# A graph network on one core: more tiles of gathered rows fetched row by row, some of them from ScalarE's queue

## The chip, the core and the metric

The kernel runs on one core of a Trainium2 chip. A core has five engines, each with its own list of instructions: TensorE (PE, matmul), VectorE (DVE), ScalarE (ACT), GpSimd (POOL) and SyncE (SP), which here only issues DMAs. The metric is the device time of one execution in microseconds (us), as the median of several runs. The engines wait for each other by semaphores; a DMA is issued by an engine, is carried out by the core's 16 DMA engines, and raises a semaphore when it has landed.

## What is computed

12,500 nodes with 96 channels, 412,500 edges (`src`, `dst`) sorted by `dst`. Each of two networks is added to its input and normalized; the edges come into it three times:

```python
# first network: two convolutions with the same edge term e
e = relu(edge_weight1 @ W_l0 + b_l0) @ W_l1 + b_l1
agg = segment_sum(relu(x[src] + e), dst)          # conv 0, on x
h = relu(relu((x + agg) @ W00 + b00) @ W01 + b01) # then conv 1 in the same way, on h
x = layernorm(x + h)
# second network
node_feat = mlp(x, W_node, ...)                   # relu, batch norm over all nodes
edge_feat = mlp(edge_attr_4, W_edge, ...)
message = mlp(concat([x[row], x[col], edge_feat]), W_msg, ...)
x = layernorm(x + segment_sum(message, col) + node_feat)
```

What costs time is `x[src]`: for each of 412,500 edges a row of 96 floats (384 bytes) must come from a table in HBM, three times, each time from another table (`x_rows`, `h_rows`, `p_rows`).

## The kernel before

**Passes, rounds, slabs, chunks.** There are three passes over the edges: `conv0`, `conv1` and `last`. A pass is a loop of 31 rounds `k` (`ITERS`). A round handles `V` = 4 slabs `j`, a slab 26 tiles of 128 edges, so 104 tiles a round. Work goes by chunks `q` of 4 tiles (the last chunk of a slab has 2): 7 a slab, 28 a round (`Q`). Slab `j` has a buffer `got[j]` (early_got and conv_got in the profile) for its gathered rows, and an index tile `idx[j]`; its edge features (`row`, conv_row) alternate between two buffers. A round's buffer is filled again for the next round as soon as the additions have read it.

**What a chunk is.** TensorE makes the edge term's hidden layer (`hidden`), ScalarE its relu (`relu_hidden`, L642), TensorE the edge term itself into `ps["pre"]` (`pre`, L1402). VectorE adds the gathered rows there (`add_gathered`, L727). This addition waits for the product and for all rows of its four tiles, and it is the place where the gathers meet the computation. Then ScalarE makes the message (`relu_message`, L668) and its second bf16 part (`second_part`, L681), VectorE the third (L686) and the one-hot matrix (L1478), and TensorE sums messages per node (`segment`, L692). `staged()` writes each engine's list: in a round it runs over the chunks, and for chunk `q` calls each stage of the engine's plan with a lag, so that a stage with lag 1 handles chunk `q - 1` there; the first round is written out, the others are a loop.

**How the rows come.** GpSimd issues an indirect DMA for each tile (`gather`, L285): 128 indices, 128 rows. It does so for 103 of the 104 tiles of a round. Before each chunk's gathers it waits until the additions of the same chunk of the round before are done (`add`). From round `NEAR` on (in the other passes from the start) it waits twice more in a chunk (`close`): for the segment sums up to some 4 chunks back and the products up to 1 chunk back, so that it does not run further ahead of the computation than that. One tile, tile 15 of slab 3 (`HAND`), comes without GpSimd: SP loads 16 places at a time into its registers (`fetch_rows`, L612, shown as TENSOR_LOAD) and issues 16 DMAs of one row each (L616), 128 rows in three groups, at slabs 1, 2 and 3 of the round. The places of a round's tile are loaded from `hand_at` (L591), a list made by the preparation from `hand_c` (L360, a list of 3968 single words) and written by `store_hand_places` (L596).

**What else SP does in a round.** For each slab: the index tile two slabs ahead (`next_idx`, L282), and the edge features (`load_rows`, L578, in the second pass also L584), after waiting for the computation to leave their buffers; in the first pass also a piece of the edge weights (L1316) and three stores of it, split for the later passes (L1323); in the last pass also `w_q`. After the last round of a pass the node layers remain; in the later rounds, stages of them stand beside the edge work (`side`).

Of the kernel before, what the change touches and what calls it, by code (L numbers as in the profile page):

```python
# [20 lines left out]
I32 = mybir.dt.int32  # L21
U8 = mybir.dt.uint8
# [5 lines left out]
T = 26  # L28
# [6 lines left out]
U = 2  # L35
LEAD = 2
EARLY = 2
# [52 lines left out]
def opening(k):  # L90

    return isinstance(k, int) and k == 0
# [31 lines left out]

def staged(eng, iters, width, plan, ahead=None, start=None, side=()):
# [24 lines left out]
    phases(eng, iters, iters if start is None else start, body)  # L150
# [15 lines left out]
def gnn_kernel(nc, a, out):  # L166
# [18 lines left out]
    PIECE = COLS // ITERS  # L185
    assert STEPS % UN == 0 and COLS % ITERS == 0 and S <= P and N < NPAD and C + R <= P

    ctx = ExitStack()
    with ctx:
# [32 lines left out]
        fits = sb("fits", [1, 1], I32)  # L222
        hand_i = [sb(f"hand_i{h}", [1, P], I32) for h in range(len(HAND))]
        ident = sb("ident", [P, P])
        node_row = sb("node_row", [P, P])
# [233 lines left out]
        def edge_pass(name, table, y=None, split_edges=False, stats=False, last=False):  # L459
# [12 lines left out]
            with ExitStack() as st:  # L472
# [79 lines left out]
                if split_edges:  # L552
                    base_bank, count_bank = ps["e"][0][:, 0:S], ps["e"][0][:, S:S + 4]
                    hand_banks = [ps["e"][0][0:ITERS, 4 + (h + 1) * P:4 + (h + 2) * P] for h in range(len(HAND))]
                iota = ps["own"][0][:, CH * C:CH * C + P]
# [6 lines left out]

                NEAR = 3

# [7 lines left out]

                def load_rows(sp, r, slab):

                    src, n = (ea_parts, 3 * D + 1) if last else (w_parts, 4)
                    at = bass.ds(slab * (T * P), T * P)
                    for i in range(3):
                        sp.dma_start(row[r][AT + i * n:AT + (i + 1) * n, :], src[:, at]).then_inc(s[f"row{r}"], 16)  # L578
                    if last:
                        sp.dma_start(row[r][KE:KE + 1, :], near[bass.ds(slab, 1), :]).then_inc(s[f"row{r}"], 16)  # L580
                    if stats:
                        for i in range(3):
                            n = 3 * D + 1
                            sp.dma_start(srow[r][i * n:(i + 1) * n, :], ea_parts[:, at]).then_inc(s[f"srow{r}"], 16)  # L584
                ROWS = 16 * (4 if last else 3)
# [15 lines left out]
                def fetch_rows(sp, k, j, final):  # L601

                    for (slab, t, _), h, lo, hi in hand_rows(HANDS, j):
# [6 lines left out]
                        for at in range(lo, hi, BATCH):  # L610
# [7 lines left out]
                        if hi == P and not final:  # L618
                            load_hand(sp, h, k + 1)
# [618 lines left out]
                def sync_windows(sp):  # L1238
                    def free(sem, k, j):

                        if not opening(k) or j >= U:
                            sp.wait_ge(s[sem], Q * k + NC_ * (j - U + 1))
                            sp.nop(nofuse=True)

                    def landed(k, j):

                        sp.wait_ge(s["add"], Q * (k - 1) + NC_ * (j + 1))
                        sp.nop(nofuse=True)

                    def slab_idx(k, j):  # L1250
                        if not opening(k):
                            landed(k, j)
                        load_idx(sp, j, k * V + j)

                    def next_idx(k, j, final):

                        if j + LEAD < V:
                            if not opening(k):
                                slab_idx(k, j + LEAD)
                        elif not final:  # L1260
                            slab_idx(k + 1, j + LEAD - V)
                        elif not last:
                            landed(k + 1, j + LEAD - V)
                            load_slab_idx(sp, idx[j + LEAD - V], j + LEAD - V, following[f"idx{j + LEAD - V}"])

                    def slab_rows(k, j):
                        r = j % U
                        free("hid", k, j)
                        if stats:
                            free("f", k, j)  # L1270
                        load_rows(sp, r, k * V + j)
                        if last:
                            free("pre", k, j)
                            _, firsts = nc.values_load_multi_w_load_instructions(
                                head_i[0:1, bass.ds((k * V + j) * NC_, NC_)], engines=(mybir.EngineType.SP,), min_val=0, max_val=N - R,
                                skip_runtime_bounds_check_because="head_i is clamped where it is made")
                            for c, h in enumerate(firsts):
                                sp.dma_start(w_q[r][C:C + R, c * C:(c + 1) * C], q_rows[bass.ds(h, R), :]).then_inc(s[f"q{r}"], 16)

                    if not split_edges:  # L1280
                        for j in range(V - LEAD, V):
                            load_idx(sp, j, j)
                        for h in range(HANDS):
                            load_hand(sp, h, 0)

                    def body(k, late, final=False):
                        if split_edges:
                            load_piece(sp, k)
                            if opening(k):
                                sp.wait_ge(s["wout"], 48)  # L1290
                        for j in range(V):
                            if late and last and j % U == 0:
                                load_features(sp, (k - START) * PAIRS + j // U)
                            next_idx(k, j, final)
                            slab_rows(k, j)
                            if split_edges and opening(k) and j == 0:
                                store_hand_places(sp)
                                for h in range(HANDS):
                                    load_hand(sp, h, 0)
# [129 lines left out]

                def scalar_windows(act):  # L1430
                    plan = [(0, lambda k, q: relu_hidden(act, q, q % 2, Q * k + q, left(k, q)))]
                    if stats:
# [8 lines left out]
                    staged(act, ITERS, Q, plan, ahead=(lambda k: copy_piece(act, k)) if split_edges else None,  # L1441
                           start=START, side=node_stages(act))

# [74 lines left out]
                def sync_general(sp):  # L1518
# [12 lines left out]
                    def body(k):  # L1531
                        if not opening(k):
                            sp.wait_ge(s["slab"], k)
                            sp.nop(nofuse=True)
                        load_slab_idx(sp, idx[0], k, s["gidx"])
                        load_rows(sp, 0, k)
                    if split_edges:
                        for j in range(V):
# [484 lines left out]
```

## Time and profile before

| | |
|---|---|
| median of 3 runs | 12119.26 us (12096.9 to 12119.43) |
| the profiled execution | 12112.23 us |
| its span, first to last instruction | 12110.4 us |
| mean granted TensorE clock, as a share of full speed | 0.666 |
| busy: TensorE, GpSimd, VectorE, ScalarE | 79%, 75%, 62%, 40% |

Times in views are of this one execution, counted from the start of the span. The views that follow are: the page (totals of the whole run and the costliest groups of instructions), the instructions of a line with what they waited for, the timeline of an engine, the waits of a stretch, and the transfers of the DMA queues. "DMA" with an engine's name and q (SPq) means issuing. "issue" is idle time for which the profile shows no cause.

### The profile page before, as it was taken

The page shows a single profiled execution, that of the slowest core. Times are in us where ns is not written, and L with a number is a line of the kernel's source. Part 1 is how long each engine was busy: PE and PEld are TensorE (multiplying, and loading weights), DVE is VectorE, ACT ScalarE, POOL GpSimd, SP SyncE. Part 2 cuts the span into 40 slices and gives each one's busy share as a digit, 9 for nine tenths or more (in the row PEclk, how much of TensorE's full clock was granted, in tenths as well). Part 3 has the DMA queues.
Part 4 walks back from the last instruction along what each step waited for, and adds up shares of the span by engine and source line. Part 5 has one row for each costly group of instructions (what it writes and reads, how often), then busy time and mean ns, then how long its engine had stood idle before and what let it go on. Part 6 is the DMA issues. An engine that isn't in the chain of part 4 may idle for free. (4 is left out here: it accounts for less than half of the span.)

```text
span 12110.4 us, 188044 instructions
## 1 busy us (share of the span) xinstructions
PE 9520.4 (79%) x34165; PEld 6798.5 (56%) x34165; DVE 7488.7 (62%) x15606; ACT 4881.3 (40%) x11020; POOL 9083.4 (75%) x9632
## 2 busy tenths in 40 slices
PE   6777777777777788899999999977777777777777
PEld 4555555555555555566666666655555555555555
DVE  6444444444444555566666666667777777777777
ACT  3333333333333334444444444444444444444444
POOL 7777777777777777777777777767777777777776
PEclk9999999999999655555555555555555555555555
DMA  4222222222222222222222222222222222222222
GB/s 99 47 48 48 50 48 48 49 48 48 50 48 48 67 52 51 52 57 55 57 56 56 57 56 57 55 52 53 51 53 54 53 54 53 53 54 53 54 53 56
DMA packets 606364, 651.29 MB, mean 54 GB/s; under 512 B 437658, under 2 KB 438263, under 8 KB 604808
## 3 DMA queue, kind: packets, MB, share of 16 engines
q0 software_dynamic: 306528, 471.44, 18.7%
q1 hardware_dynamic: 247204, 144.39, 5.1%
q10 hardware_dynamic: 51712, 27.54, 0.9%
q14 instruction: 873, 7.15, 0.2%
q8 instruction: 47, 0.77, 0.0%
HBM read 604.75 MB, written 39.45 MB: 53 GB/s over the span
## 5 line engine op out<-in xcount | busy, mean ns | idle before, releaser
L1402 PE MATMUL ps_pre<-w_e,conv_hid 97*128 97x96 f32 x12896 | 3272.2, 433 | 1155.4 <-DVE conv_part L686 1141.4
L1402 PEld LDWEIGHTS ps_pre<-w_e,conv_hid 97*128 97x128 f32 x12896 | 2878.6, 327 | 1901.5 <-issue 1304.2
L1402 PE MATMUL ps_pre<-last_w_q,last_hid 128*128 128x96 f32 x6448 | 1627.6, 432 | 1107.0 <-issue 508.1
L1402 PEld LDWEIGHTS ps_pre<-last_w_q,last_hid 128*128 128x128 f32 x6448 | 1440.7, 327 | 1495.2 <-issue 788.1
L668 ACT ACTIVATE conv_part<-ps_pre 128x384 bf16<-128x384 f32 x1736 | 817.3, 471 | 3525.5 <-DVE ps_pre L727 3511.1
L285 POOL DMA_INDIRECT early_got<-p_rows,early_idx x1612 | 1525.6, 946 | 514.7 <-issue 443.0
L285 POOL DMA_INDIRECT early_got<-h_rows,early_idx x1612 | 1524.9, 946 | 511.9 <-issue 473.8
L692 PE MATMUL ps_win<-conv_part,conv_hot 128*112 128x288 bf16 x6448 | 1907.1, 446 | 1.5 <-DVE conv_part L686 1.4
L285 POOL DMA_INDIRECT early_got<-in_x_rows,early_idx x1612 | 1527.3, 947 | 493.8 <-issue 441.6
L285 POOL DMA_INDIRECT last_got<-p_rows,early_idx x1581 | 1496.2, 946 | 482.0 <-issue 422.9
L285 POOL DMA_INDIRECT conv_got<-h_rows,early_idx x1581 | 1494.3, 945 | 481.9 <-issue 442.9
L285 POOL DMA_INDIRECT conv_got<-in_x_rows,early_idx x1581 | 1494.2, 945 | 482.0 <-issue 419.5
L727 DVE TENSOR_TENSOR ps_pre<-ps_pre,early_got 128x384 f32<-128x384 f32 x1302 | 698.6, 537 | 1642.4 <-DMA early_got<-in_x_rows,early_idx 717.8
L727 DVE TENSOR_TENSOR ps_pre<-ps_pre,conv_got 128x384 f32<-128x384 f32 x868 | 465.8, 537 | 1463.4 <-DMA conv_got<-in_x_rows,early_idx 929.8
L692 PEld LDWEIGHTS ps_win<-conv_part,conv_hot 128*112 128x112 bf16 x6448 | 1293.6, 215 | 79.2 <-DVE conv_part L686 3.4
L642 ACT ACTIVATE conv_hid<-ps_hid 96x512 f32<-96x512 f32 x1736 | 970.8, 559 | 785.0 <-PE ps_hid L629 598.8
L629 PE MATMUL ps_hid<-conv_row,w_hid 12*96 12x512 bf16 x1736 | 1088.1, 627 | 67.9 <-issue 29.1
L1478 DVE TENSOR_TENSOR conv_hot<-ps_own,rel 128x448 bf16<-128x448 f32 x1736 | 1012.2, 583 | 35.6 <-PE ps_win L692 22.7
L681 ACT CAST conv_part<-ps_pre 128x384 bf16<-128x384 f32 x1736 | 789.5, 455 | 596.8 <-DVE ps_pre L675 581.2
L692 PE MATMUL ps_win<-last_part,last_hot 128*112 128x291 bf16 x3224 | 964.0, 450 | 1.3 <-DVE last_part L686 1.2
L686 DVE TENSOR_TENSOR conv_part<-ps_pre,conv_part 128x384 bf16<-128x384 f32 x1736 | 905.1, 521 | 60.7 <-issue 53.0
L681 ACT CAST last_part<-ps_pre 128x384 bf16<-128x384 f32 x868 | 398.6, 459 | 1324.6 <-DVE ps_pre L675 1324.6
(259 smaller groups left out, 10743.0 us busy)
## 6 DMA issues: line engine op xcount, KB each, us to landing
conv_got<-in_x_rows SPq DMA_DIRECT2D x3968, 0.4 KB
conv_got<-h_rows SPq DMA_DIRECT2D x3968, 0.4 KB
last_got<-p_rows SPq DMA_DIRECT2D x3968, 0.4 KB
conv_row<-ea_parts SPq DMA_DIRECT2D x372, 84.5 KB
last_row<-ea_parts SPq DMA_DIRECT2D x372, 84.5 KB
early_got<-in_x_rows,early_idx POOLq DMA_INDIRECT x1612
early_got<-h_rows,early_idx POOLq DMA_INDIRECT x1612, 2.5
early_got<-p_rows,early_idx POOLq DMA_INDIRECT x1612
```

Source lines behind the costliest of these rows:

```text
L285: gp.indirect_dma_start(to[:, t * C:(t + 1) * C], None, table, bass.IndirectOffsetOnAxis(index[:, t:t + 1], 0)).then_inc(sem, 16)
L629: pe.matmul(ps["hid"][0][0:HC, 0:nt * P], w_hid[:], row[r][AT:AT + K, t0 * P:(t0 + nt) * P], start=True, stop=True).then_inc(s["hid"], 1)
L642: act.activation(hid[b][0:C, 0:nt * P], ps["hid"][0][0:C, 0:nt * P], ACT.Relu).then_inc(s["rhid"], 1)
L668: act.activation(part_of(q, 0, nt)[:, :, 0:C], m3, ACT.Relu).then_inc(s["part0"], 1)
L681: act.copy(part_of(q, 1, nt)[:, :, 0:C], tiles_of(ps["pre"][b], nt, C)).then_inc(s["part1"], 1)
L686: v.tensor_tensor(part_of(q, 2, nt)[:, :, 0:C], tiles_of(ps["pre"][b], nt, C), part_of(q, 1, nt)[:, :, 0:C], ALU.subtract).then_inc(s["par ...
L692: return pe.matmul(bank[0:W, 0:3 * M].rearrange("p (i c) -> p i c", i=3), hot_b[:, t * W:(t + 1) * W], parts, start=start, stop=stop)
L727: v.tensor_tensor(at, at, got[j][:, t0 * C:(t0 + nt) * C], ALU.add).then_inc(s["add"], 1)
L1402: mm = pe.matmul(ps["pre"][q % 2][:, t * C:(t + 1) * C], hid[q % 2][0:P if last else C1, t * P:(t + 1) * P], w_q[j % U][:, c * C:(c + 1) * ...
L1478: v.tensor_tensor(hot[q % 2][:, 0:nt * W].rearrange("p (t w) -> p t w", w=W), iota[:, 0:W].unsqueeze(1).to_broadcast([P, nt, W]), rel[:, b ...
```

## The change

`HAND` names three tiles in place of one: tile 23 of slab 3, tile 23 of slab 2, and tile 15 of slab 2. `HAND_OF` says how many of them come by rows: three in the first pass, two in the second, one in the last. SP brings the first two whole and 32 rows of the third; the other 96 rows of the third, in the first pass alone, come by ScalarE, four at each of 24 chunks: eight chunks at the end of the round before, sixteen of the round. So that ScalarE's queue can do so, `staged` gets a last round written out (`final`).

The loads of index tiles and edge features move from SP to ScalarE's plan, each after the last chunk of a slab (`next_rows` with lag 1, `next_idx` with lag 2, `next_srows` with lag 3). `near_products` keeps the loads of `w_q` of the last pass on SP. `store_hand_places`, now of three lists, stands first on SP in the first pass; ScalarE waits for it (`hand_kept`) and brings 32 rows before its first chunk. The preparation loads three lists `hand_c`. GpSimd's closer waits begin in round 6 of the first pass (`NEAR`).

The diff, cut to its core:

```diff
-LEAD = 2
-HAND = [(V - 1, 15, ((1, 0, 48), (2, 48, 96), (3, 96, P)))]
-HAND_OF = {"conv0": 1, "conv1": 1, "last": 1}
+ACT_ROWS = (32, P)
+HAND = [(V - 1, 23, ((1, 0, 32), (2, 32, 96), (3, 96, P))), (2, 23, ((0, 0, 64), (1, 64, P))), (2, 15, ((0, 0, ACT_ROWS[0]),))]
+ACT_FROM, ACT_UNTIL, ACT_AT_ONCE = 20, 16, 4
+HAND_OF = {"conv0": 3, "conv1": 2, "last": 1}
...
+def act_rows(q):
+
+    turns = [*range(ACT_FROM, Q), *range(ACT_UNTIL)]
+    if q not in turns:
+        return range(0)
+    lo = ACT_ROWS[0] + ACT_AT_ONCE * turns.index(q)
+    return range(min(lo, ACT_ROWS[1]), min(lo + ACT_AT_ONCE, ACT_ROWS[1]))
...
-                NEAR = 3
+                NEAR = 6
...
                 def sync_windows(sp):
...
+                    if split_edges:
+                        store_hand_places(sp)
+                    for h in range(HANDS):
+                        load_hand(sp, h, 0)
 
                     def body(k, late, final=False):
                         if split_edges:
                             load_piece(sp, k)
-                            if opening(k):
-                                sp.wait_ge(s["wout"], 48)
                         for j in range(V):
                             if late and last and j % U == 0:
                                 load_features(sp, (k - START) * PAIRS + j // U)
-                            next_idx(k, j, final)
-                            slab_rows(k, j)
-                            if split_edges and opening(k) and j == 0:
-                                store_hand_places(sp)
-                                for h in range(HANDS):
-                                    load_hand(sp, h, 0)
+                            if last:
+                                near_products(k, j)
                             fetch_rows(sp, k, j, final)
...
                 def scalar_windows(act):
...
+                        if q == ACT_FROM:
+                            act.wait_ge(s["act_idx"], 16 * (k + 1))
+                            act.nop(nofuse=True)
+                            if not opening(k):
+                                act.wait_ge(s["add"], Q * (k - 1) + NC_ * slab_a + tile_a // CH + 1)
+                            act.nop(nofuse=True)
+                        for p in rows:
+                            if (p - ACT_ROWS[0]) % BATCH == 0:
+                                _, places_a[:] = nc.values_load_multi_w_load_instructions(
...
+                            act.dma_start(to[p:p + 1, 4 * tile_a * C:4 * tile_a * C + ROW_B],
...
+                    def next_rows(k, q):
+
+                        j, c, _, _ = chunk(q)
+                        if c == NC_ - 1 and not (closing(k) and j + U >= V):
+                            act.wait_ge(s["hid"], Q * k + q + 1)
+                            act.nop(nofuse=True)
+                            load_rows(act, j % U, k * V + j + U)
...
+                    def next_idx(k, q):
...
+                        act.wait_ge(s["add"], Q * k + q + 1)
+                        act.nop(nofuse=True)
+                        if not closing(k):
+                            load_idx(act, j, (k + 1) * V + j)
...
+                    if HANDS == len(HAND):
+                        act.wait_ge(s["hand_kept"], 16 * (len(HAND) + 2))
+                        act.nop(nofuse=True)
+                        load_places(0)
+                        for q in range(ACT_FROM, Q):
+                            bring_rows(0, q)
...
-                    plan += [(2, lambda k, q: second_part(act, q, q % 2, Q * k + q)), (1, message)]
+                    plan += [(2, lambda k, q: second_part(act, q, q % 2, Q * k + q)), (1, message), (1, next_rows), (2, next_idx)]
+                    if HANDS == len(HAND):
+                        plan += [(0, next_places)]
+                    if stats:
+                        plan += [(3, next_srows)]
```

SP in the loop of the first pass, before, from the last batch at slab 1 on: a batch is one TENSOR_LOAD (16 places) and 16 rows (conv_got<-in_x_rows).

```order
L612 TENSOR_LOAD hand_i
L616 DMA conv_got<-in_x_rows 1x384 x16
L1247 REGISTER_ALU
L282 ISA [waits conv0_add]
L282 DMA early_idx<-in_src_t 128x26
L578 REGISTER_ALU [waits conv0_hid]
L578 DMA conv_row<-w_parts 4x3328 x3
L612 TENSOR_LOAD hand_i [waits conv0_hand_idx0,conv0_add]
L616 DMA conv_got<-in_x_rows 1x384 x16
```

Between the rows of one slab and those of the next stand the load of an index tile and three loads of edge features, with waits for additions (`add`) and hidden layers (`hid`) of the current round.

SP in the loop of the first pass, after, around the last two batches at slab 0.

```order
L635 DMA conv_got<-in_x_rows 1x384 x16
L626 REGISTER_ALU [waits conv0_hand_idx2]
L631 TENSOR_LOAD hand_i [waits conv0_add]
L635 DMA conv_got<-in_x_rows 1x384 x16
L631 TENSOR_LOAD hand_i
L635 DMA conv_got<-in_x_rows 1x384 x16
L610 ISA
L610 DMA hand_i<-hand_at 1x128
L626 REGISTER_ALU [waits conv0_hand_idx0]
L631 TENSOR_LOAD hand_i [waits conv0_add]
L635 DMA conv_got<-in_x_rows 1x384 x16
```

Batch now follows batch, 18 in a round in place of 8; the waits left are for places (`hand_idx`) and for additions of the round before.

ScalarE in the loop of the first pass, before: two chunks, L642 the hidden layer, L681 the second part, L668 the message.

```order
L668 ACTIVATE conv_part<-ps_pre 128x4x96 [waits conv0_seg,conv0_add]
L640 REGISTER_ALU
L642 ACTIVATE conv_hid<-ps_hid 96x512 [waits conv0_pre,conv0_hid]
L681 CAST conv_part<-ps_pre 128x4x96 [waits conv0_rem]
L668 ACTIVATE conv_part<-ps_pre 128x4x96 [waits conv0_seg,conv0_add]
```

The same engine after, around the end of a slab (L687 the message, L661 the hidden layer, L700 the second part, L594 edge features, L1433 a register load, L1436 rows).

```order
L97 REGISTER_ALU [waits conv0_add]
L687 ACTIVATE conv_part<-ps_pre 128x2x96 [waits conv0_seg]
L594 ISA [waits conv0_hid]
L594 DMA conv_row<-w_parts 4x3328 x3
L1433 TENSOR_LOAD act_i
L1436 DMA conv_got<-in_x_rows 1x384 x4
L659 REGISTER_ALU
L661 ACTIVATE conv_hid<-ps_hid 96x512 [waits conv0_pre,conv0_hid]
L700 CAST conv_part<-ps_pre 128x2x96 [waits conv0_rem]
L97 REGISTER_ALU [waits conv0_add]
L687 ACTIVATE conv_part<-ps_pre 128x4x96 [waits conv0_seg]
```

Three loads, a register load and four rows have come between a chunk's message and the next chunk's hidden layer; at most other chunks it is the four rows alone.

## Rows read from the trace of the kernel before

**Rows 1.** The page: busy time and share of each engine; two of six groups of gathers.

```profile
PE 9520.4 (79%) x34165; PEld 6798.5 (56%) x34165; DVE 7488.7 (62%) x15606; ACT 4881.3 (40%) x11020; POOL 9083.4 (75%) x9632
...
L285 POOL DMA_INDIRECT early_got<-in_x_rows,early_idx x1612 | 1527.3, 947 | 493.8 <-issue 441.6
...
L285 POOL DMA_INDIRECT conv_got<-in_x_rows,early_idx x1581 | 1494.2, 945 | 482.0 <-issue 419.5
```

**Rows 2.** Gathers (L285) from 1000 to 2000 us: idle before, who waited (us, times).

```profile
  issue: 211.6, 694
...
  DVE ps_pre L727: 447.6, 173
```

**Rows 3.** GpSimd timeline: start, us, instruction, idle before; first pass, three places.

```profile
2.88 1.14 POOL L285 DMA_INDIRECT early_got<-in_x_rows,early_idx  x1 [2.45 <-DMA early_idx<-in_src_t]
...
135.41 0.95 POOL L285 DMA_INDIRECT early_got<-in_x_rows,early_idx  x1 [0.30 <-issue]
...
3996.76 0.94 POOL L285 DMA_INDIRECT conv_got<-in_x_rows,early_idx  x1 [0.30 <-issue]
```

**Rows 4.** What additions (L727) waited for: 97 to 197, then 297 to 397 us.

```profile
  PE ps_pre L1402: 37.6, 29
...
  DMA conv_got<-in_x_rows,early_idx: 22.8, 8
```

**Rows 5.** SP's timeline from 2000 to 2140 us; repeats are one row (x32).

```profile
2007.79 11.99 SPq L616 DMA_DIRECT2D conv_got<-in_x_rows  x32
...
2020.43 1.60 SPq L1323 DMA_DIRECT2D ea_parts<-conv_e_p  x3
...
2026.06 0.40 SPq L1316 DMA_DIRECT2D conv_e_f<-in_ea_nat  x1
...
2075.68 18.54 SPq L616 DMA_DIRECT2D conv_got<-in_x_rows  x48
...
2103.96 18.35 SPq L616 DMA_DIRECT2D conv_got<-in_x_rows  x48
```

**Rows 6.** SP's register loads (ns min/median/max), 2000 to 2130 us; its quickest rows (timeline).

```profile
L612 SPq TENSOR_LOAD <-hand_i x8: 1135/1229/1252, 2006.5 to 2116.0; - x8
...
2007.79 2.85 SPq L616 DMA_DIRECT2D conv_got<-in_x_rows  x9
```

**Rows 7.** SP's timeline, 0 to 170 us.

```profile
11.48 21.04 SPq L1691 DMA_DIRECT2D ident<-in_ident  x1
...
34.58 23.23 SPq L1691 DMA_DIRECT2D w_msg_e<-in_w_msg_e  x1
...
96.67 18.65 SPq L616 DMA_DIRECT2D conv_got<-in_x_rows  x48
```

**Rows 8.** DMA by queue (packets, MB, share): 26 to 33, then 34 to 56 us.

```profile
q1 hardware_dynamic: 4200, 0.47, 64.9%
...
q1 hardware_dynamic: 64, 0.03, 1.0%
```

**Rows 9.** VectorE's timeline at the last addition of the first pass.

```profile
4000.29 0.37 DVE L727 TENSOR_TENSOR ps_pre<-ps_pre,conv_got 128x192 f32<-128x192 f32 x1 [1.46 <-DMA conv_got<-in_x_rows,early_idx]
```

**Rows 10.** ScalarE's groups, 2000 to 3000 us: message (L668).

```profile
L668 ACT ACTIVATE conv_part<-ps_pre 128x384 bf16<-128x384 f32 (+1 forms) x217 | 102.2, 471 | 486.8 <-DVE ps_pre L727 483.2 <-PE ps_win L692 3.2
```

**Rows 11.** Second pass, 5000 to 6000 us: waits (us, times, longest); row loads (ns).

```profile
DVE ps_pre L727 <- DMA conv_got<-h_rows,early_idx: 88.7, 61, 3.4
...
DVE ps_pre L727 <- DMA early_got<-h_rows,early_idx: 41.2, 36, 2.5
...
L578 SPq DMA_DIRECT2D conv_row<-w_parts x93: 248/256/348, 5019.3 to 5988.5; - x93
...
L584 SPq DMA_DIRECT2D conv_row<-ea_parts x93: 306/317/369, 5020.3 to 5989.6; - x93
```

**Rows 12.** A store of ScalarE (timeline) and SP's rows (ns), 2497 to 2500 us.

```profile
2498.12 0.38 ACTq L864 DMA_DIRECT2D h_rows<-h_out  x1
...
L616 SPq DMA_DIRECT2D conv_got<-in_x_rows x9: 224/225/266, 2497.2 to 2499.8; - x9
```

More of the change, by code:

```diff
@@ L122, in wait, with staged @@
         eng.wait_ge(self.sem, len(self.names) * i + self.names.index(name) + 1)
-def staged(eng, iters, width, plan, ahead=None, start=None, side=()):
+def staged(eng, iters, width, plan, ahead=None, start=None, side=(), final=False):
     parts = V // U
@@ L149, in body @@
                     stage(k - 1, q - lag + width)
-    phases(eng, iters, iters if start is None else start, body)
+    start = iters if start is None else start
+    if final:
+        phases(eng, iters - 1, start, body)
+        body(iters - 1, 2)
+    else:
+        phases(eng, iters, start, body)
     for place, stage in side:
@@ L617, in fetch_rows @@
                                              bytes_of[bass.ds(place, ROW_B)].unsqueeze(0)).then_inc(s[f"hand{h}"], 16)
-                        if hi == P and not final:
+                        if (j, lo, hi) == HAND[h][2][-1] and not final:
                             load_hand(sp, h, k + 1)
@@ L1266, in slab_rows @@
[L1266 to L1278, printed above, removed]
@@ L1280, in sync_windows @@
-                    if not split_edges:
-                        for j in range(V - LEAD, V):
-                            load_idx(sp, j, j)
-                        for h in range(HANDS):
-                            load_hand(sp, h, 0)
+                        _, firsts = nc.values_load_multi_w_load_instructions(
+                            head_i[0:1, bass.ds((k * V + j) * NC_, NC_)], engines=(mybir.EngineType.SP,), min_val=0, max_val=N - R,
+                            skip_runtime_bounds_check_because="head_i is clamped where it is made")
@@ L1430, in scalar_windows, with load_places, bring_rows @@
                 def scalar_windows(act):
+                    slab_a, tile_a, _ = HAND[-1]
+                    places_a = []
+                    def load_places(k):
+                        act.dma_start(act_i[:], hand_at[len(HAND) - 1:len(HAND), bass.ds(k * P, P)]).then_inc(s["act_idx"], 16)
+                    def bring_rows(k, q):
+                        rows = act_rows(q)
+                        if not rows:
+                            return
+                        to = got[slab_a][:].bitcast(U8)
+                        if q == ACT_FROM:
[7 more added lines that the diff above has]
+                                _, places_a[:] = nc.values_load_multi_w_load_instructions(
+                                    act_i[0:1, p:min(p + BATCH, P)], engines=(mybir.EngineType.Activation,), min_val=0, max_val=4 * C * (NPAD - 1),
+                                    skip_runtime_bounds_check_because="src names rows of the table, and the padding its last one")
+                            act.dma_start(to[p:p + 1, 4 * tile_a * C:4 * tile_a * C + ROW_B],
+                                          bytes_of[bass.ds(places_a[(p - ACT_ROWS[0]) % BATCH], ROW_B)].unsqueeze(0)
+                                          ).then_inc(s[f"hand{len(HAND) - 1}"], 16)
@@ new lines, in next_places, with closing @@
+                    def next_places(k, q):
+                        if q < ACT_FROM:
+                            bring_rows(k, q)
+                            if q == ACT_UNTIL and not closing(k):
+                                load_places(k + 1)
+                        elif not closing(k):
+                            bring_rows(k + 1, q)
+                    def closing(k):
+                        return isinstance(k, int) and k == ITERS - 1
+                    def next_rows(k, q):
[4 more added lines that the diff above has]
+                            load_rows(act, j % U, k * V + j + U)
@@ new lines, in next_srows @@
+                    def next_srows(k, q):
+                        j, c, _, _ = chunk(q)
+                        if c == NC_ - 1 and not (closing(k) and j + U >= V):
+                            act.wait_ge(s["f"], Q * k + q + 1)
+                            act.nop(nofuse=True)
+                            load_srows(act, j % U, k * V + j + U)
+                    def next_idx(k, q):
+                        j, c, _, _ = chunk(q)
+                        if c < NC_ - 1:
+                            return
+                        act.wait_ge(s["add"], Q * k + q + 1)
+                        act.nop(nofuse=True)
+                        if not closing(k):
+                            load_idx(act, j, (k + 1) * V + j)
+                        elif not last and j < V - 1:
+                            load_slab_idx(act, idx[j], j, following[f"idx{j}"])
```

51 lines of the change are left out of this document (24 added, 27 removed).

## Prediction

> **What bounds the kernel now.** I read the page first: its busy line and its costliest groups [rows 1]. The reader is to see that none of the engines looks full (TensorE 79%, GpSimd 75%), and that GpSimd has 9579 gathers in six groups of 1612 and 1581, 946 ns each. The page does not say that these are the bound; the view of line 285 does [rows 2]. Its engine stands 694 times for "issue", which is for nothing that the profile shows, 0.30 us each (211.6 / 694), so gathers follow each other every 1.25 us, in a stretch where VectorE waits 448 us of 1000 for what they bring. The timeline shows the same from end to end [rows 3]: the first pass's gathers (1612 + 1581 = 3193) run from 2.88 to 3997.7, which is 3193 x 1.25 = 3991 and 4 us over. The next limit must be looked for in VectorE's additions [rows 4]: at the start they lag behind the gathers, and the 29 in 100 us wait for TensorE alone. That is 3.45 us a chunk, 96.6 us for a round of 28 chunks, against 103 x 1.25 = 128.8 us for a round of gathers. So they catch up, and 200 us later they wait for gathers too. Last I read the queue that the change loads: SP's [rows 5, 6]. In a round of the first pass it brings 128 rows in three stretches and then has long pauses.
>
> **What goes.** A tile that comes by rows needs no gather. First pass: two tiles a round less, 62 gathers x 1.25 = 77.5 us of GpSimd's time. Second pass: 31 x 1.25 = 38.8 us. Last pass: the same 103, no change. If GpSimd stayed the bound everywhere, that would be 116 us.
>
> **What SP has to do in the first pass.** 288 rows in 18 batches, each one register load and 16 rows. From one round's three stretches [rows 5]: 11.99 + 18.54 + 18.35 us, with the register load ahead of each (1.23, [rows 6]) 52.6 us for 8 batches, 6.57 each. 18 x 6.57 = 118.3 us. Beside them SP keeps: three loads of places (from the last row, 2007.79 + 11.99, to the next store 0.65 us, in which one of them stands, about 0.45 each: 1.3), the three stores and what follows them (1.8), the load of a piece (0.5), the way back to the head of the loop (2022.03 to 2026.06, where nothing is waited for: 4.0 with the checks there), and six group heads of 0.15. That is 8.5, so a round of SP takes 126.8 us. A round of gathers now takes 101 x 1.25 = 126.3 us. The two are level, with SP not ahead. In the order on record for the change SP's row batches stand one behind the other, and the waits between them are for additions of the round before, which are long done when SP gets there.
>
> **Why level is not enough.** The additions begin late and must catch up, as they do now. With SP's round at 126.8 they can't: each round needs SP's 288 rows (the last of them for chunk 26), so VectorE makes no more than one round in 126.8 us, not in 96.6. GpSimd runs a round ahead of it until round 6, from which on a gather waits for products and segments a few chunks back (NEAR), and there GpSimd stands still until VectorE is near. Its lead is lost. The first pass then ends by SP's clock: start of its rows + 31 rounds.
>
> **When SP's rows start.** Now its first register load is at 96.67 - 1.23 = 95.4 us [rows 7]. Ahead of it come two more lists of 3968 single words (hand_c). One such list went through in the 7 us from 26 to 33 us, with 4200 packets of that queue [rows 8]; then ScalarE's large load (x_cols) came, and in the next 22 us the queue moved 64 packets, while SP stood 23.23 us at w_msg_e [rows 7]. The new lists begin just ahead of that load and finish behind it. Bounds: nothing (they fit where SP stands anyway) and 42 us (each costs a stand of 21.04 as the first list did). I take 2 x 4.5 = 9 us, the first list's drain without what went ahead of it, as the engines are free behind the large load, and 1.5 us for two more stores and two more loads. So the rows start at 106. ScalarE, which brings 32 rows first, starts the chunks at about 122, with GpSimd's second round due at 132.9 (135.41 less two gathers, [rows 3]): no stall there.
>
> **The first pass.** Chunk 26 of round 0 is added at 106 + 118.3 + 2 (heads and loads) + 2 (landing, an estimate: the last gather ends at 3997.70 and its addition begins 2.6 us on, [rows 3, 9]) = 228.3. Thirty rounds of 126.8 are 3804, the last addition follows 2.5 us on: 4034.8, where now it ends at 4000.7 [rows 9], so +34. With rounds of 126.3, the gathers' own floor, it is +19. I take 126.5 and +25. For SP's round the bounds are 122.8 (batches of 6.35, each row at the pace of the nine that took 2.85 us at best and no stand for fetching: the additions gain 3.5 us a round until round 6, and then go by the gathers: 228.3 - 4 + 6 x 122.8 + 24 x 126.3 + 2.5 = 3995, so -6) and about 129 (ScalarE's rows in SP's way, below): +100. Each us of SP's round over 126.3 costs 30 us.
>
> **ScalarE in the first pass.** Per chunk it gets four rows (4 x 0.33 = 1.3 us), a quarter of a register load (0.3) and a share of the four loads of a slab that SP had (0.2): 1.8 us. It now waits 486.8 us for 217 additions, 2.24 us each [rows 10], and these issues stand just there, behind the message and ahead of the next hidden layer. So they are hidden; a chunk with three loads, a register load and four rows (3.7 us) runs over by 1.5 and the next makes it good. Without that cover it would be 1.8 x 28 = 50 us a round, but the round of additions has 30 us to spare even so. The first chunk of a round may also pay a return to the loop's head, as SP does.
>
> **The second pass.** SP's 256 rows are 16 x 6.57 + 5 = 110 us, under 127.5 of the gathers, so GpSimd stays the bound: -38.8. ScalarE gets seven loads a slab (3 of 256 ns, 3 of 317 ns, one taken as 360, and their checks, about 0.6: 2.7 us for 7 chunks, 0.39 each, [rows 11]). VectorE's waits for gathers there are 88.7 + 41.2 us in 1000, some 8 rounds of 28 chunks, 0.59 each: covered, thinly. If all of it lay on the path, 0.39 x 28 = 11 us a round would eat up the 16 us of cover, and no more. The last pass has the same loads on ScalarE and the same gathers: 0.
>
> **The sum.** 12110.4 + 25 - 38.8 = 12096.6 for the span, with the 1.8 us around it 12098 for the profiled execution, which stands 7 us below the median of the runs: 12105 to compare.
>
> **The rivals.**
> SP a little faster (round below 125.4: batches of 6.5 and a shorter way back): the first pass gives back less than 14 us, 12080 to 12094. For it: the batches of the last stretch shown are 6.53. Against it: 18 batches in a row leave no pause in which fetching could catch up.
> GpSimd the bound throughout: 12119 - 116 = 12003. It needs additions that catch up before round 6, so SP's round near 110. No row says that.
> Cheap register loads: if one cost SP half of what its row shows, 0.6 us, its round would be 18 x 5.94 + 8.5 = 115.4, chunk 26 would come at 217, and the pass end at 217 + 6 x 115.4 + 24 x 126.3 + 2.5 = 3943, -57; in all 12023. The Trainium skill, DMA: Bandwidth & Descriptors, "Latency and other measured facts", gives about 600 ns as the floor of such a load. Here sixteen values take 1135 to 1252 ns [rows 6], so I give this case little.
> Slower: ScalarE's rows hold up SP's. Both go to the same 16 DMA engines, and SP's row takes 225 ns of its queue now. If each of 96 rows costs SP 23 ns or more, a tenth of that, its round passes 129 and the kernel loses 60 us and more: 12180; it is slower from a round of 127.8 on. Against it: ScalarE's store at 2498.12 lies among SP's rows, and these took 224 to 266 ns, median 225 [rows 12].
> ScalarE late in the second pass, when its node work begins: 12150.
>
> **How the numbers follow.** About 0.2% (24 us) is what a measurement of this kernel can tell. Forecast, SP and gathers level (rounds of 125.4 to 127.8): 0.43, within 0.2%. SP faster 0.25, GpSimd the bound 0.06, cheap loads 0.02: faster 0.33. Rows in each other's way 0.20, ScalarE late 0.04: slower 0.24. The range takes in the round's bounds: 12070 to 12180; the two cases near 12010 stay out.
>
> **What would show it.** SP's rows in the first pass without a pause, some 126 us a round; GpSimd's gathers standing once for 50 to 100 us near 132.9 + 5 x 126.3 = 764 us, for TensorE; VectorE's additions waiting for rows that no index names; the first pass's last addition between 4012 and 4035; the second pass's gathers 39 us shorter. It is wrong if SP pauses for additions in most rounds, if the gathers never stand, or if the second pass keeps its length.

## The result: slower, and all of it in the first pass

| | before | after |
|---|---|---|
| median of 11 runs each | 12119.44 us (12096.9 to 12120.83) | 12151.8 us (12143.49 to 12154.7) |
| span of the profiled execution | 12110.4 | 12148.8 |
| last addition of the first pass ends | 4000.7 | 4073.2 |
| from there to the last addition of the second pass | 4013.9 | 3979.5 |
| from there to the last addition of the last pass | 4030.6 | 4030.7 |

The ratio is 1.0029, with an interval of 1.002 to 1.0038. The second pass gained 34 us, the last pass nothing, and the first pass lost 72.5. So the question is the first pass, where GpSimd has 62 gathers fewer.

The page after, busy times and GpSimd's groups of the first two passes (columns as in [rows 1]; the gather is now L301):

```profile
PE 9517.7 (78%) x34167; PEld 6784.8 (56%) x34167; DVE 7515.2 (62%) x15610; ACT 4892.3 (40%) x11020; POOL 9000.3 (74%) x9539
...
L301 POOL DMA_INDIRECT early_got<-in_x_rows,early_idx x1612 | 1528.2, 948 | 640.6 <-issue 452.1
...
L301 POOL DMA_INDIRECT conv_got<-h_rows,early_idx x1550 | 1466.3, 946 | 473.0 <-issue 425.4
L301 POOL DMA_INDIRECT conv_got<-in_x_rows,early_idx x1519 | 1437.0, 946 | 464.1 <-issue 407.9
```

A gather costs what it did, 946 to 948 ns. New is idle time ahead of the gathers of the first pass's first two slabs: 640.6 us where [rows 1] has 493.8.

The timeline of GpSimd after shows where (start, duration, idle before and its end in brackets):

```profile
145.26 0.95 POOL L301 DMA_INDIRECT early_got<-in_x_rows,early_idx  x1 [13.00 <-DMA early_idx<-in_src_t]
...
833.37 0.95 POOL L301 DMA_INDIRECT early_got<-in_x_rows,early_idx  x1 [56.21 <-PE ps_win L711]
...
863.72 0.94 POOL L301 DMA_INDIRECT early_got<-in_x_rows,early_idx  x1 [23.15 <-PE ps_pre L1384]
...
1377.10 0.95 POOL L301 DMA_INDIRECT early_got<-in_x_rows,early_idx  x1 [3.57 <-PE ps_pre L1384]
...
2020.98 0.94 POOL L301 DMA_INDIRECT early_got<-in_x_rows,early_idx  x1 [2.73 <-PE ps_pre L1384]
...
2149.72 0.95 POOL L301 DMA_INDIRECT early_got<-in_x_rows,early_idx  x1 [2.65 <-PE ps_pre L1384]
```

Three kinds of stands are to be seen. At 132 us GpSimd stands 13 us for an index tile, whose load is now ScalarE's; the prediction had no stall there. Once, at 777 us, it stands 56 us, and 23 more at 841, while the closer waits of round 6 let the computation come near; the prediction had 50 to 100 us at 764. The third kind is new: from 990 us on it stands once in a round, 21 times in 24 rounds, 2.4 to 4.9 us each. Less the 0.3 us that stand before any gather, that is 55 us. Each is a wait for a product (PE ps_pre), the closer wait at the third gather of a round's second chunk, for all products of the round before. So a round has 101 x 1.25 + 2.5 = 128.8 us, which happens to be what 103 gathers took before.

SP after, around 2000 to 2140 us, beside [rows 5]:

```profile
2026.79 38.25 SPq L635 DMA_DIRECT2D conv_got<-in_x_rows  x96
...
2066.84 37.57 SPq L635 DMA_DIRECT2D conv_got<-in_x_rows  x96
...
2105.05 1.61 SPq L1305 DMA_DIRECT2D ea_parts<-conv_e_p  x3
2110.49 0.40 SPq L1298 DMA_DIRECT2D conv_e_f<-in_ea_nat  x1
```

And its waits from 2000 to 3000 us (us in total, times, longest), all of them:

```profile
SPq L627 <- DVE ps_pre L746: 12.6, 6, 2.9
```

SP's rows follow each other as forecast, but SP is not who is waited for there: it waits itself, some 2 us in a round, for the additions of the round before.

What makes the product late is at the head of ScalarE's loop. ScalarE after, with the last message but one of a round (L687), its four rows (L1436), the copy of the piece of edge weights (`copy_piece`, L1312) and the next hidden layer:

```profile
2010.57 0.49 ACT L687 ACTIVATE conv_part<-ps_pre 128x384 bf16<-128x384 f32 x1 [1.68 <-DVE ps_pre L746]
2010.64 1.21 ACTq L1436 DMA_DIRECT2D conv_got<-in_x_rows  x4
2014.77 0.51 ACT L1312 COPY ps_e<-conv_e_f 128x416 f32<-128x416 f32 x1 [3.71 <-issue]
```

The same place before:

```profile
2066.02 0.49 ACT L668 ACTIVATE conv_part<-ps_pre 128x384 bf16<-128x384 f32 x1 [3.11 <-DVE ps_pre L727]
2066.48 0.51 ACT L1330 COPY ps_e<-conv_e_f 128x416 f32<-128x416 f32 x1
```

Before, the copy starts as the message ends. After, it starts 3.7 us later: the rows' issues run to 2011.85, and then 2.9 us pass before the loop's head goes on. Behind the copy stand VectorE's five operations on the piece, and behind these its work for the chunks. VectorE and TensorE after:

```profile
2015.40 0.59 DVE L1321 CAST conv_e_p<-ps_e 128x416 bf16<-128x416 f32 x1 [4.87 <-ACT ps_e L1312]
...
2018.43 0.55 DVE L705 TENSOR_TENSOR conv_part<-ps_pre,conv_part 128x384 bf16<-128x384 f32 x1
```

```profile
2019.04 1.17 PE L1384 MATMUL ps_pre<-w_e,conv_hid 97*128 97x96 f32 x4 [8.23 <-DVE conv_part L705]
```

VectorE waits 4.87 us for the copy, TensorE 8.23 us for VectorE, and the product of the round's last chunk, for which GpSimd stands, comes at 2020.2.

The three rounds without such a stand, 8, 9 and 30, tell the same. They are the ones that ScalarE does not reach by a way back: it has just left a loop. The rows are issued there too, and the copy is late by them alone, 1.02 to 1.15 us. Round 8, with its copy and the gather that waits for all products of the round before:

```profile
1114.66 0.51 ACT L1312 COPY ps_e<-conv_e_f 128x416 f32<-128x416 f32 x1 [1.07 <-issue]
...
1121.10 0.94 POOL L301 DMA_INDIRECT early_got<-in_x_rows,early_idx  x1 [0.30 <-issue]
```

The theory to test: **ScalarE's return to its loop's head has become dear and has four row issues ahead of it; the piece behind it makes the products late once in a round, and GpSimd's closer wait turns that into lost gathers.** The rivals: the loads moved to ScalarE slow the additions; SP's rows, or the shared DMA engines, set the round.

### The profile page after: what moved, and what is told of

Same layout as the page of the kernel before. It is cut to its first block and busy times, and to the rows that moved or that the text cites. A ratio compares the mean times of both kernels' runs of the same rounds, so it can differ in the third digit from the quotient of the medians.

```text
span 12148.8 us, 212691 instructions
## 1 busy us (share of the span) xinstructions
PE 9517.7 (78%) x34167; PEld 6784.8 (56%) x34167; DVE 7515.2 (62%) x15610; ACT 4892.3 (40%) x11020; POOL 9000.3 (74%) x9539
## 5 line engine op out<-in xcount | busy, mean ns | idle before, releaser
L301 POOL DMA_INDIRECT early_got<-in_x_rows,early_idx x1612 | 1528.2, 948 | 640.6 <-issue 452.1
L301 POOL DMA_INDIRECT early_got<-p_rows,early_idx x1612 | 1525.2, 946 | 514.8 <-issue 431.5
L301 POOL DMA_INDIRECT early_got<-h_rows,early_idx x1612 | 1526.3, 947 | 512.6 <-issue 458.3
L687 ACT ACTIVATE conv_part<-ps_pre 128x384 bf16<-128x384 f32 x1736 | 818.9, 472 | 2609.5 <-DVE ps_pre L746 2599.5
L301 POOL DMA_INDIRECT last_got<-p_rows,early_idx x1581 | 1496.5, 947 | 482.3 <-issue 428.7
L301 POOL DMA_INDIRECT conv_got<-h_rows,early_idx x1550 | 1466.3, 946 | 473.0 <-issue 425.4
L301 POOL DMA_INDIRECT conv_got<-in_x_rows,early_idx x1519 | 1437.0, 946 | 464.1 <-issue 407.9
L661 ACT ACTIVATE conv_hid<-ps_hid 96x512 f32<-96x512 f32 x1736 | 974.5, 561 | 1743.2 <-issue 880.9
L733 DVE BATCH_NORM_STATS2 conv_parts<-conv_feat 96x6 f32<-96x512 f32 x868 | 564.9, 651 | 626.7 <-ACT conv_feat L667 618.6
L694 DVE SCALAR_TENSOR_TENSOR ps_pre<-ps_pre,conv_part 128x384 f32<-128x384 f32 x1736 | 914.4, 527 | 0.1
```

The source lines that it names most:

```text
L301: gp.indirect_dma_start(to[:, t * C:(t + 1) * C], None, table, bass.IndirectOffsetOnAxis(index[:, t:t + 1], 0)).then_inc(sem, 16)
L661: act.activation(hid[b][0:C, 0:nt * P], ps["hid"][0][0:C, 0:nt * P], ACT.Relu).then_inc(s["rhid"], 1)
L687: act.activation(part_of(q, 0, nt)[:, :, 0:C], m3, ACT.Relu).then_inc(s["part0"], 1)
L694: v.scalar_tensor_tensor(out=m3, in0=m3, scalar=0.0, in1=part_of(q, 0, nt)[:, :, 0:C], op0=ALU.max, op1=ALU.subtract).then_inc(s["rem"], 1)
L733: v.bn_stats(parts[:, c * 6:(c + 1) * 6], feat[b][:, 0:nt * P]).then_inc(s["bn"], 1)
```

## Experiments

The kernels ran on several chips, so the ratio is to runs of the kernel before on the same chip; the other columns are from one profiled execution each, for the kernel before the one shown above. "Copy late" is the start of the piece's copy less the end of ScalarE's instruction before it (median of rounds 10 to 27 of the first pass), "stand" is GpSimd's idle time over the usual 0.3 us, per round of the same rounds, and "round" is the distance of their first additions.

| kernel | ratio (interval) | copy late | stand | round | first pass ends |
|---|---|---|---|---|---|
| before | 1 | 0.0 | 0.0 | 128.75 | 4000.7 |
| after | 1.0029 (1.002 to 1.0038) | 3.62 | 2.45 | 128.85 | 4073.2 |
| e1, two tiles | 0.9943 (0.9927 to 0.996) | 0.0 | 0.0 | 127.32 | 3962.7 |
| e2, no closer waits | 0.997 (0.996 to 0.9981) | 6.66 | 0.0 | 126.47 | 4004.5 |
| e3, piece later | 0.9979 (0.997 to 0.9989) | (moved) | 0.0 | 126.12 | 4007.2 |
| e4, before with a longer loop | 1.0032 (1.002 to 1.0043) | 2.31 | 0.90 | 129.67 | 4034.6 |
| e7, rows inside the round | 1.0005 (0.9995 to 1.0015) | 2.37 | 1.04 | 127.16 | 4035.7 |
| e8, moved loads alone | 1.0002 (0.9993 to 1.0012) | 0.0 | 0.0 | 128.51 | 3996.9 |
| e6, third tile all by ScalarE | 0.993 (0.9914 to 0.9947) | (moved) | 0.05 | 126.20 | 3950.1 |

**e1: ScalarE's tile undone.**

```diff
-HAND_OF = {"conv0": 3, "conv1": 2, "last": 1}
+HAND_OF = {"conv0": 2, "conv1": 2, "last": 1}
```

> Two tiles by rows in the first pass too, none by ScalarE. Theory (ScalarE's loop of the first pass, grown by 96 row issues, takes 2.6 to 2.9 us to return to its head where it took 0.26, just where the piece of edge weights waits for it, and GpSimd's closer wait passes that on as 2.6 us a round): the return is 0.3 us again, GpSimd's gathers stand nowhere at the round's head, its rounds are 102 x 1.25 = 127.5 us, and SP with 256 rows (113 us a round) catches up; the first pass ends near 3970 in place of 4073, the kernel at about 12045 us. Rival (the loads of index tiles and edge features on ScalarE cost it the time): the rounds stay at 128.9 us, the kernel at 12110 or more. Rival (SP's rows are too slow for the additions): the first pass gains only what SP's shorter round gives at its start.

Measured: 12039.51 us beside 12108.52, the first pass ends at 3962.7. The copy follows the message at once again:

```profile
1922.03 0.49 ACT L687 ACTIVATE conv_part<-ps_pre 128x384 bf16<-128x384 f32 x1 [1.93 <-DVE ps_pre L746]
1922.51 0.51 ACT L1312 COPY ps_e<-conv_e_f 128x416 f32<-128x416 f32 x1
```

Undoing the third tile takes 110 us off the first pass, though GpSimd has 31 gathers more. Most of that is the lead: SP has 32 rows a round fewer here, and the stands of 56 and 23 us shrink to one of 5 us, at 779 us. So e1 changes SP's part and ScalarE's at once, and which of them made the stand of each round is left to the runs below. The loads stay on ScalarE, so they are not the cause; that they cost nothing lasting is what e8 asks by itself.

**e8: the moved loads alone** (`HAND_OF` is 1 in all passes).

> The changed kernel with one tile by rows in every pass, so that of the change only the moved loads, the longer preparation and the later closer waits are left. Theory (these cost nothing that lasts, as GpSimd's rounds of 128.8 us bound each pass): the length of before, 12105 to 12125 where that stands at 12109. Rival (the loads on ScalarE slow the second pass and the start): 12130 or more.

Measured: 12099.42 us beside 12096.25, no difference. The first additions come at 111.1 in place of 97.4, but GpSimd bounds that pass and its lead covers this.

**e2: GpSimd without its closer waits in the first pass.**

```diff
                     with gp.Fori(NEAR if split_edges else 1, ITERS) as k:
-                        body(k, near=True)
+                        body(k, near=not split_edges)
```

> The changed kernel without the closer waits of GpSimd for products and segment sums in the first pass. Theory: ScalarE's return stays at 2.6 us and more, but GpSimd no longer stands for it; rounds go by SP, 125.8 us, in place of 128.9 from round 9 on; the first pass ends near 4020 in place of 4073, the kernel near 12100. Rival (SP's rows or the shared DMA engines set the round of 128.9): no change, 12150.

Measured: 12072.46 us beside 12108.52, 36 us less, where the expectation (12100 beside 12119) had 19 less. GpSimd stands no more, and the first pass goes by SP, in rounds of 126.47 us. VectorE's waits from 2000 to 3000 us show it: once in a round the additions wait some 13 us for rows that no index names, which are SP's.

```profile
DVE ps_pre L746 <- DMA conv_got<-in_x_rows: 106.4, 8, 13.7
```

The copy is 6.66 us late here, but it waits for SP's load of the piece:

```profile
1990.49 0.51 ACT L1312 COPY ps_e<-conv_e_f 128x416 f32<-128x416 f32 x1 [6.54 <-DMA conv_e_f<-in_ea_nat]
```

So this copy says nothing about the return. What e2 shows is that without the coupling SP and the shared DMA engines allow rounds of 126.47: neither of them set the 128.85.

**e3: the piece away from the loop's head**, on ScalarE and VectorE (both are written by `staged`).

```diff
-        if ahead:
-            ahead(k)
         for q in range(width):
+            if ahead and q == 4:
+                ahead(k)
```

> The changed kernel with the piece of edge weights (ScalarE's copy and VectorE's five operations) handled ahead of chunk 4 of a round, not at its head behind ScalarE's return. Theory: return and piece no longer add up, GpSimd's stand of 2.6 us a round falls below 1, rounds near 127, the kernel 30 to 50 us faster, 12100 to 12120. Rival (the return alone, or the row issues, make the stand): 12140 to 12150.

Measured: 12083.53 us beside 12108.52, better than expected. The return is as dear as before the edit (2.55 us, median of the later loop) and has its rows ahead of it, but nothing of the piece hangs on it. The stands of each round are gone, as GpSimd's waits from 2000 to 3000 us show, after first, then e3:

```profile
POOL early_got L301 <- PE ps_pre L1384: 28.4, 29, 3.1
```

```profile
POOL early_got L301 <- PE ps_pre L1384: 6.1, 20, 0.3
```

The longest wait for a product is down from 3.1 us to 0.3, with the closer waits and all rows in place.

**e4: the kernel before with a longer loop on ScalarE**: 168 waits for a semaphore that is always there, six a chunk. The expectation speaks of two passes; the edit is in the first alone.

```diff
                     plan += [(2, lambda k, q: second_part(act, q, q % 2, Q * k + q))]
+                    if split_edges:
+                        plan += [(0, lambda k, q: [(act.wait_ge(s["ef"], 16), act.nop(nofuse=True)) for _ in range(6)])]
+                    plan += [(1, message)]
```

> The kernel before, with 168 more instructions a round on ScalarE in the first two passes: waits for a semaphore that is always there already, six a chunk. Theory: ScalarE's return to its loop's head in the first pass goes from 0.26 to about 2.6 us, the piece comes 2.4 us later and GpSimd stands up to 1 to 2 us at each round's head: 12119 becomes 12135 to 12170, all of it in the first pass. Rival (length doesn't matter, the row issues and loads do): 12119.

Measured: 12146.44 us beside 12108.52, and the first pass ends 34 us later. Nothing of the change is in this kernel, yet the copy is late and GpSimd stands:

```profile
1959.62 0.51 ACT L1330 COPY ps_e<-conv_e_f 128x416 f32<-128x416 f32 x1 [2.34 <-issue]
```

Here 168 waits more in the loop were enough to make the return dear, and a dear return is enough for part of the loss.

**e7: no rows at the last two and the first two chunks of a round**, five at each of 20 others.

```diff
-    turns = [*range(ACT_FROM, Q), *range(ACT_UNTIL)]
+    turns = [*range(ACT_FROM, Q - 2), *range(2, ACT_UNTIL)]
```

> The changed kernel with ScalarE's rows five at each of 20 chunks, none at the last two and the first two chunks of a round. Theory (ScalarE's return of 2.6 us with the piece behind it makes the stand, its rows add little): GpSimd still stands some 2 us at each round's head, rounds near 128.5 us, 12135 to 12150. Rival (the four rows issued ahead of the return make it): no stand, rounds of 126.4, 12085 to 12100.

Measured: 12101.85 us beside 12096.25, 6 us more than the kernel before. Both expectations were written for a kernel before of 12109 to 12119; against that, the theory had 16 us more at least and the rival 9 less at least, so this lies between them. The return alone does not make the whole stand: without the rows the copy is 2.37 us late and the stand falls from 2.45 to 1.04 (the edit takes them off two chunks on either side of the return; which of these count was not tried). The theory has to be mended: return and rows add up. Over the kernels with the piece at the loop's head and the closer waits on, copy and stand go together: 0.0 and 0.0, 2.31 and 0.90, 2.37 and 1.04, 3.62 and 2.45. Over these few points some 1.2 to 1.4 us of delay are covered and the rest is lost, which also fits the 1.02 to 1.15 us without a stand in rounds 8, 9 and 30. So the rows' 1.3 us cost more than half of the stand, as they come on top of a return that had used up the cover.

**e6: the third tile wholly by ScalarE**, six rows at each of 22 chunks, with the piece at chunk 4; SP has 256 rows.

```diff
-ACT_ROWS = (32, P)
+ACT_ROWS = (0, P)
...
-(2, 15, ((0, 0, ACT_ROWS[0]),))]
-ACT_FROM, ACT_UNTIL, ACT_AT_ONCE = 20, 16, 4
+(2, 15, ())]
+ACT_FROM, ACT_UNTIL, ACT_AT_ONCE = 20, 16, 6
```

> Three tiles in the first pass, the third one wholly by ScalarE (128 rows, six at each of 22 chunks), SP with 256 rows, and the piece of edge weights ahead of chunk 4. Theory (without the stand at the round's head it is SP's round of 126 us for 288 rows that keeps the first pass at 4004 to 4007): SP's round is 113 us, the additions catch up, GpSimd's rounds of 126.3 bound the pass, which ends near 3935, the kernel near 12010. Rival (ScalarE's rows hold the additions up): the pass ends at 4000 or later, the kernel at 12075 or more.

Measured: 12012.96 us beside 12096.25, the lowest ratio of all, though its interval overlaps that of e1. The first pass ends at 3950.1 (expected 3935), 57 us sooner than in e3, though ScalarE issues a third more rows. The rounds are as long as in e3; what is gone is the lost lead: GpSimd stands 2.7 us at 817 us, where in e3 it stood 54 us from 781 us on and 12 more behind that. So SP's 288 rows are what kept e3 at 4007: SP and the gathers were level, as the prediction had it, and ScalarE's rows do not hold up the additions.

**Three that ask how far it goes.** In e5 the last pass, too, has two tiles (on top of e1).

> Two tiles by rows in all three passes, none by ScalarE. Theory (GpSimd's gathers bound every pass as long as SP and ScalarE keep up): the last pass, too, has 31 gathers x 1.25 = 38.8 us less than with one tile, rounds of 127.5 us, SP with 256 rows and the loads of w_q near 120 us a round: 12040 less 39, about 12000. Rival (SP's queue in the last pass is too full, or TensorE at the lower clock becomes the bound): the last pass keeps its length, 12040 or more.

Measured: 12128.86 us beside 12096.25, slower; the first two passes are as in e1, and a round of the last pass takes 132.4 us. VectorE's waits there from 9000 to 10000 us:

```profile
DVE last_w_q L1564 <- DMA last_w_q<-q_rows: 86.1, 14, 8.2
```

The rows of `w_q` are loaded by SP behind its row batches, and VectorE waits some 6 us for them each time. SP itself waits for nothing there, where in e1 it waited 388 us of these 1000. So the rival's first half held: SP's queue is full.

In e9 (on top of e6) the second pass has three tiles as well.

> The kernel with the third tile wholly by ScalarE and the piece ahead of chunk 4, now with three tiles by rows in the second pass too. If GpSimd still bounds that pass, its rounds are 126.3 us and it ends 39 us sooner: 11975 where two tiles gave 12013. Rival (ScalarE, which in the second pass also has the edge features' relu and seven loads a slab, is late with its rows, and the closer waits pass that on): the second pass is as long as with two tiles or longer, 12013 or more.

Measured: 12821.04 us beside 12095.43. The rounds of the second pass take 156 us, and VectorE waits for ScalarE:

```profile
DVE conv_parts L733 <- ACT conv_feat L667: 445.9, 181, 5.1
```

The kernel before has 140.7 us of this wait in the same window. The row issues stand in the queue that also makes the edge features, and that they make these late is the likely reason, but no run tells it from others; ScalarE is not full, as it still waits 190 us of these 1000 for VectorE's additions. In e10 (on top of e6) ScalarE's tile lies in slab 3, so that no rows go ahead of its first chunk, and SP has both tiles of slab 2.

> Three tiles in the first pass, ScalarE's tile now the one of slab 3, whose 128 rows come at chunks 2 to 23 of the same round, so that ScalarE issues no rows before its first chunk; SP has the two tiles of slab 2; the piece stays ahead of chunk 4. Theory (the 27 us that GpSimd stood at 132 us with the third tile wholly by ScalarE came from the index load behind those rows): that stand falls below 10 us, the first pass ends 15 to 25 us sooner than its 3950, the kernel at 11990 to 12000. Rival (the later additions at the start make no difference, as GpSimd's lead covers them, or SP's order is worse): 12013.

Measured: 12050.94 us beside 12095.43, slower than e6, and neither what theory nor rival had. The stand at 132 us shrank from 27.1 to 6.9 us as expected, but another of 17.3 us came at 204 us, the first pass ended at 3958.0, and the two passes behind it took 23 us more than in e6. Why was not followed up.

## Why the prediction was wrong

**What goes, and the gathers' price**: right. 946 to 948 ns and 1.25 us apart, as before.

**SP's round**: right. 126.8 was worked out and 126.5 put into the sum; where nothing else holds the pass up it is 126.47 (e2). Row issues at 227 ns (median of 301, from 2000 to 2130 us) show that ScalarE's rows are not in SP's way, which was the larger slower rival. Register loads of 16 values took 1133 to 1283 ns there, median 1228, so that the rival of cheap loads fell. The Trainium skill states a floor of some 600 ns for such a load (DMA: Bandwidth & Descriptors, "Latency and other measured facts"). SP's loads of 16 values stay above it, but it is no floor here: VectorE's loads of a single value took 300 to 635 ns, median 306 (372 of them, after).

**The start**: near. Rows from 102.9 us, forecast 106. "No stall there" missed: GpSimd stood 13 us at 132 us, as much as the later stand came late, at 777 us in place of 764. The lists `hand_c` stood SP for 50.9 us, yet the two later stands of [rows 7], 21 and 23 us, went with it.

**The lost lead**: right in place and size, 79 us from 777 us on. Up to there the pass went by SP's clock, as forecast: from 200 to 760 us additions wait nine times, 87.6 us in all, for rows that no index names. From 900 to 3900 us they never do, so "ends by SP's clock" fails from round 7 on.

**ScalarE in the first pass**: wrong, and this step failed the whole. It set the cost of ScalarE's new work at nothing, "hidden", because it compared 1.8 us a chunk with the mean wait of 2.24 us [rows 10]. It named the return to the loop's head ("may also pay a return"), and gave it no price, no place and no follower. The cover is not the same at every chunk: at the loop's head the wait for the addition is over, and the piece, VectorE's five operations and the product hang on ScalarE's next instruction. There the rows and the return cost 3.6 us of delay, and 2.45 us of a round for GpSimd. The 55 us of these stands are more than the 47.5 by which the first pass ended later than the +25 taken for it; the rest, the part that SP and gathers set, was a little better than forecast (4004 to 4007 in e2 and e3, where 4026 was taken).

**The second pass**: right in kind, -34.4 for -38.8. The last pass: 0 for 0.

So the sum of 12098 misses the profiled execution (12150.65) by 52 us: 55 of stands and 4 in the second pass, less 7 in the rest of the first, and the kernel is slower in place of the same. That the result lay inside the range is luck, and so is that the rival "ScalarE late in the second pass" had 12150: that pass gained 34 us. The larger slower rival was about rows that come late, and the loss came from one instruction behind the rows, in the first pass.

## What to carry to other kernels

Work that is put on an engine's queue "into its waits" has to be compared with the wait at each place, not with the mean, and above all at the head of a loop. There, follow the next instruction to who hangs on it. And where a producer is held close to its consumer by a wait (here one chunk), a single delay of the consumer in a round is paid by the producer in full beyond a small slack (here 1.2 to 1.4 us): such a wait turns a delay of the consumer into lost time of the producer. e3 shows it from the side of the delay; e2, without the wait, has no stand, though there SP sets the pace.

## What the runs showed of the hardware

The way back to a loop's head is cheap or dear, with little between. On ScalarE, as the median of a loop, it is 0.25 to 0.26 us in the first pass before, in e1 and in e8 (175 to 246 instruction records in a round of the loop), but 2.6 to 3.1 us after (427 to 450) and 2.6 us in e4 (343 to 366). On ScalarE, VectorE, GpSimd and SP no loop of up to 259 records is dear in any run here, and none from 427 on is cheap. Between these, length is not all of it: ScalarE's second-pass loop of 281 records takes 2.6 to 2.9 us in the kernel before and 0.24 in e4, where it is the same code behind a longer first pass, and one of 357 takes 2.6 us after and 0.22 in e6, and VectorE's loop of the last pass, 383 records, takes 3.5 us before and 0.27 after. What else decides was not tried. TensorE's loops of 438 to 518 records return in about 0.1 us in every kernel here.
